# Target one-hots per window in one set of four slots, sources one group ahead

## The chip, the cores and the metric

The kernel runs on one core of a Trainium2 chip, as one program. The metric is the device time in microseconds (us), the median of several runs. The engines are TensorE (PE in the rows, PEld its weight loads), VectorE (DVE), ScalarE (ACT), GpSimd (POOL) and SyncE (SP), which here issues transfers. A "q" behind an engine's name in a row is its sequencer or queue. The granted clock (PEclk) is TensorE's clock as a share of its full speed.

## The reference

A graph network of four blocks on 3125 nodes with 96 features and 103125 edges, which come sorted by their target. Every block adds to x, each behind a layer norm and a ReLU.

```python
edge_index = jnp.stack([src, dst])
h = jnp.maximum(_layernorm(x, axis=-1), 0.0)
x = x + _L0_gnn_ref(h, edge_index)          # 10 steps of out = A_norm @ out * 0.9 + h * 0.1
h = jnp.maximum(_layernorm(x, axis=-1), 0.0)
x = x + _L1_gnn_ref(h, edge_index, edge_attr_64, ...)   # gated messages per edge, mean at the target
h = jnp.maximum(_layernorm(x, axis=-1), 0.0)
x = x + _L2_gnn_ref(h, edge_index, ...)     # two graph convolutions, unweighted sums
h = jnp.maximum(_layernorm(x, axis=-1), 0.0)
x = x + _L3_gnn_ref(h, edge_index, edge_weight, ...)    # two convolutions with edge weights
```

The sums over edges in blocks 0, 2 and 3 are products with dense 3125 x 3125 matrices: C, which counts the edges between two nodes, and W, which sums their weights. The stage in question makes C, its transpose CT and W from the edge list.

## The kernel before

`edge_ranges` makes tables of where each target's edges lie. `build_matrices` then makes the matrices. `propagate`, `gated_edges`, `residual_gcn` and `weighted_gcn` compute the four blocks. A barrier stands between the stages, so the next one starts when this one is through.

**Tiling.** 25 node tiles of 128 target nodes; a node tile is 16 windows of 8 targets; four windows are a group, so there are 100 groups and 400 windows. A window's edges lie in three or four chunks of 128 edges, one edge per partition. For each chunk TensorE multiplies a source one-hot S (128 edges by 128 values of the source's low bits) with a target one-hot M (128 edges by 200: 8 targets by 25 source tiles). S comes in three parts: plain (part 0, counts for C) and times the high and low part of the weight (parts 1 and 2, for W). A window is thus 9 or 12 products of 128x200 into its own PSUM bank; the four banks serve windows modulo 4. A group has a flag `past`: over 0, some window needs the fourth chunk; over 1, one needs still more (`one_more`), which does not occur in the traced run.

**Who does what for group g (b = g modulo 2).**

- SyncE, `store`: at the head of group g it waits for `s_made` (group g's one-hots), issues the load of the source table `sw` of group g+2 (line 428), and then stores each window of W when it is evacuated (line 443). After four groups it stores the C block of the node tile (line 445). All of this is one queue, in this order.
- GpSimd, `columns`: after `s_hot` it makes the target columns `kw` (lines 399, 405).
- VectorE, `group`: waits until group g-2 is through TensorE (`s_built`, line 513), then makes S part 0 (`sources`, line 477, increments `s_hot`), M (`targets`, line 483: one instruction for three chunks of four windows, and a shorter one ahead of it where `past` is over 0), and S parts 1 and 2 (`weighted`, line 489). The last one increments `s_made`. S and M have two buffers each, by b.
- TensorE, `node_tile`: waits for `s_made` once per group, and for the bank of each window (`s_evac`); multiplies (line 560). After window 1 of each node tile it transposes the previous tile's C block, 25 transposes (`turn`, line 578). Its loop (line 605) runs over four node tiles, six times, after one tile ahead of it.
- ScalarE: evacuates each window, C part at line 626 and W part at line 630, the latter when the store four windows back has landed; and the transposed blocks into CT (line 617).

`Wwin` (the W windows on their way out), and one of two C blocks, lie in the memory of the node features x, which is free at this time; their rows read `nodes_x`. The other C block is `build_Cblk`. Semaphores have head starts, so that the first groups need no waits: `s_built` of 8 (two groups) is one.

## Time and profile before

| what | before |
|---|---|
| median of 3 runs | 2752.81 us (2749.1 to 2752.83) |
| profiled execution | 2752.81 us |
| its span in the trace | 2751.1 us |
| TensorE busy over the span | 2261.1 us (82%), 18893 instructions |
| VectorE busy | 1608.0 us (58%), 3079 |
| ScalarE busy | 1379.8 us (50%), 2752 |
| GpSimd busy | 1072.4 us (39%), 1226 |
| mean granted clock | 0.776 |

The span is the time from the first to the last recorded instruction. An instruction's row gives its start, its duration and, in brackets, how long its engine sat idle before it and who released it. A merged row with a count has its first start and the time to its last end. "A <- B" in the table of waits means that A's engine stood idle until B ended. Starting an engine's next instruction may overlap the end of the one before.

### The profile page before, as it was taken

The page shows a single profiled execution, that of the slowest core. Times are in us where ns is not written, and L with a number is a line of the kernel's source. Part 1 is how long each engine was busy: PE and PEld are TensorE (multiplying, and loading weights), DVE is VectorE, ACT ScalarE, POOL GpSimd, SP SyncE. Part 2 cuts the span into 40 slices and gives each one's busy share as a digit, 9 for nine tenths or more (in the row PEclk, how much of TensorE's full clock was granted, in tenths as well). Part 3 has the DMA queues.
Part 4 walks back from the last instruction along what each step waited for, and adds up shares of the span by engine and source line. Part 5 has one row for each costly group of instructions (what it writes and reads, how often), then busy time and mean ns, then how long its engine had stood idle before and what let it go on. Part 6 is the DMA issues. An engine that isn't in the chain of part 4 may idle for free. (4 is left out here: it accounts for less than half of the span.)

```text
span 2751.1 us, 57201 instructions
## 1 busy us (share of the span) xinstructions
PE 2261.1 (82%) x18893; PEld 2126.8 (77%) x18894; DVE 1608.0 (58%) x3079; ACT 1379.8 (50%) x2752; POOL 1072.4 (39%) x1226
## 2 busy tenths in 40 slices
PE   2877787778999999968888888877888738869998
PEld 1777777668999999857777777777777738869998
DVE  7866677664444344566666666666666663465455
ACT  1665666542333333236555555555555533257686
POOL 2544444420000000067777777777777712200000
PEclk6999899978999999955555555555555559969999
DMA  1433343330000000154444444444444444086271
GB/s 58 140 119 112 116 122 119 116 106 1 2 2 2 2 2 2 44 152 115 109 115 109 117 108 116 109 116 108 116 109 115 110 159 165 2 355 245 72 287 43
DMA packets 182798, 283.01 MB, mean 103 GB/s; under 512 B 73811, under 2 KB 150614, under 8 KB 177206
## 3 DMA queue, kind: packets, MB, share of 16 engines
q1 hardware_dynamic: 143894, 200.51, 23.0%
q0 software_dynamic: 38688, 79.28, 11.2%
q8 instruction: 176, 2.88, 0.5%
q14 instruction: 40, 0.33, 0.0%
HBM read 210.54 MB, written 69.15 MB: 102 GB/s over the span
## 5 line engine op out<-in xcount | busy, mean ns | idle before, releaser
L1140 POOL DMA_INDIRECT layer_R<-source_terms,layer_srcs x800 | 781.4, 977 | 243.7 <-issue 243.7
L1372 PE MATMUL layer_zp<-layer_right,layer_left 96*128 96x192 f32 x1342 | 475.0, 540 | 168.1 <-DVE layer_left L1159 165.7
L1372 PEld LDWEIGHTS layer_zp<-layer_right,layer_left 96*128 96x128 f32 x1342 | 407.7, 330 | 184.9 <-DVE layer_left L1159 177.8
L931 PEld LDWEIGHTS layer_acc<-layer_U,graph_CT 128*128 128x128 f16 x6250 | 517.7, 98 | 28.3 <-issue 24.5
L931 PE MATMUL layer_acc<-layer_U,graph_CT 128*128 128x192 f16 x6250 | 521.8, 247 | 20.9 <-DVEq L780 20.9
L560 PE MATMUL build_win<-build_M,build_S 128*128 128x200 f16 x3948 | 389.1, 261 | 149.3 <-DVE build_S L489 121.5
L560 PEld LDWEIGHTS build_win<-build_M,build_S 128*128 128x128 f16 x3948 | 352.8, 102 | 180.7 <-issue 55.6
L1393 PEld LDWEIGHTS layer_acc<-layer_hot,layer_G 128*98 128x98 f32 x1648 | 259.8, 262 | 114.1 <-DVE layer_aggT L1213 113.9
L1393 PE MATMUL layer_acc<-layer_hot,layer_G 128*98 128x32 f32 x1648 | 276.0, 335 | 51.2 <-DVE layer_aggT L1213 51.2
L2130 PE MATMUL layer_acc<-layer_V,layer_turn 128*128 128x96 f32 x2500 | 287.8, 278 | 0.7 <-issue 0.7
L2130 PEld LDWEIGHTS layer_acc<-layer_V,layer_turn 128*128 128x128 f32 x2500 | 285.9, 195 | 0.9 <-issue 0.9
L1318 ACT ACTIVATE layer_y<-layer_R 128x1152 f32<-128x1152 f32 x135 | 156.3, 1158 | 236.8 <-DVE layer_R L1187 236.8
L1187 DVE TENSOR_TENSOR layer_R<-layer_zp,layer_R 128x1152 f32<-128x1152 f32 x135 | 182.4, 1351 | 144.5 <-DMA layer_R<-source_terms,layer_srcs 144.2
L1129 POOL IOTA layer_place<- 128x1 f32 x1 | 0.1, 137 | 589.4 <-POOLq L666 589.4
L1192 DVE SCALAR_TENSOR_TENSOR layer_z<-layer_R,layer_y 128x576 f32<-128x576 f32 (+1 forms) x136 | 102.8, 756 | 214.3 <-ACT layer_y L1325 214.3
L2058 ACT ACTIVATE layer_turn<-layer_ring 128x2048 f32<-128x2048 f32 x49 | 201.1, 4117 | 29.8 <-PE layer_acc L2130 29.8
L399 POOL TENSOR_TENSOR build_bases<-build_bases,build_stride 128x4 f32<-128x4 f32 x101 | 99.7, 987 | 262.3 <-DVE build_S L477 259.9
L785 DVE TENSOR_TENSOR layer_h<-layer_h,layer_acc 128x96 f32<-128x96 f32 x250 | 63.6, 254 | 217.8 <-ACT layer_h L865 217.2
L1312 ACT ACTIVATE layer_gate<-layer_z 128x480 f32<-128x480 f32 x135 | 77.5, 574 | 220.8 <-DVE layer_z L1194 220.8
L630 ACT ACTIVATE nodes_x<-build_win,edges_unscale 128x200 f32<-128x200 f32 x400 | 172.6, 432 | 24.9 <-DMA W_blocks<-nodes_x 24.5
L1987 DVE COPY layer_turn<-layer_ring 128x1152 f32<-128x1152 f32 x49 | 116.9, 2388 | 112.5 <-PE layer_acc L2130 112.3
L865 ACT ACTIVATE layer_h<-layer_acc 128x96 f32<-128x96 f32 x250 | 62.5, 250 | 209.4 <-PE layer_acc L931 209.4
(306 smaller groups left out, 2992.2 us busy)
## 6 DMA issues: line engine op xcount, KB each, us to landing
layer_ring<-W_blocks SPq DMA_DIRECT2D x41, 1600.0 KB, 7.5
W_blocks<-nodes_x SPq DMA_DIRECT2D x400, 100.0 KB, 1.7
layer_left<-in_attr SPq DMA_DIRECT2D x68, 384.0 KB
layer_C<-C_blocks SPq DMA_DIRECT2D x25, 800.0 KB, 19.1
layer_R<-source_terms,layer_srcs POOLq DMA_INDIRECT x800
C_blocks<-nodes_x SPq DMA_DIRECT2D x13, 800.0 KB, 5.0
C_blocks<-build_Cblk SPq DMA_DIRECT2D x12, 800.0 KB, 5.0
layer_rows<-target_rows SPq DMA_DIRECT2D x68, 96.0 KB
```

The costliest lines, as they stand in the source:

```text
L560: mm = pe.matmul(out, S[:, b, part, 2 * i + u, :, :].rearrange("p a z -> p (a z)"), M[:, b, u, i, :, :].rearrange("p a z -> p (a z)"), sta ...
L630: nc.scalar.activation(Wwin[:, u % 4, :], win[:, u % 4, WC:2 * WC], ACT.Copy, scale=unscale[:, :]).then_inc(s_evac, 1)
L931: mm = pe.matmul(acc[:, k % RING, 0:2 * D], CT[:, t, k * P:(k + 1) * P], U[:, cur, t, :, :].rearrange("p a f -> p (a f)"), start=(t == 0), ...
L1140: nc.gpsimd.indirect_dma_start(R[:, i, u, :], None, P_d, bass.IndirectOffsetOnAxis(ap=at_u, axis=0)).then_inc(s_R[i], 16)
L1187: nc.vector.tensor_tensor(R[:, i, 0:n, :], zp[h][:, 0:n, 0:D2], R[:, i, 0:n, :], ALU.add).then_inc(s_add, 1)
L1192: nc.vector.scalar_tensor_tensor(z[:, h, 0:n, D:], R[:, i, 0:n, D:D2], 0.0, y[:, h, 0:n, D:], ALU.max, ALU.add)
L1318: nc.scalar.activation(y[:, h, 0:n, :], R[:, i, 0:n, :], ACT.Abs).then_inc(s_abs, 1)
L1372: pe.matmul(out[u], left[:, i, u * P:(u + 1) * P], right[:, i, :], start=(u % 2 == 0), stop=False, skip_group_check=True)
L1393: mm = pe.matmul(acc[h][0:DG, 0:QW], G[:, h, u, :], hot[:, h, u, :], start=(u == 0), stop=(u == last))
L1987: nc.vector.tensor_copy(turn[:, u % RT, KA:, :], ring[:, s, :, KA:].rearrange("p d k -> p k d")).then_inc(s_turn2, 1)
L2058: nc.scalar.activation(turn[:, u % RT, 0:KA, :], ring[:, s, :, 0:KA].rearrange("p d k -> p k d"), ACT.Copy).then_inc(s_turn, 1)
L2130: mm = pe.matmul(acc[:, n % 4, 0:D], turn[:, (base + n) % RT, k, :], V[:, i, k, :], start=(k == 0), stop=(k == NT - 1))
```

## The change

The target one-hots M are made per window instead of per group, in one set of four slots (window modulo 4) instead of two sets. `kw` is laid out by window. The sources and weighted copies of group g+1 are made between the targets of group g: targets of window 0, sources of g+1, targets of window 1, first weighted copy, targets of window 2, second weighted copy, targets of window 3. The sources of g+1 wait for `s_built` of all windows of group g-1. `s_made` counts windows instead of groups, and TensorE waits for it at each window. GpSimd's columns are released by the first targets of the group before (`s_made`) instead of its sources. SyncE's load of the table waits for the first targets of the group. VectorE's loop has an inner loop over b, so its code holds one group instead of two; the tests for `past` are made per window. M now lies in the memory of x (its rows read `nodes_x`), and both C blocks are in `build_Cblk`.

```diff
-        kw = m.sb("kw", [P, 2, CH, GW, 2], F16)
+        kw = m.sb("kw", [P, 2, GW, CH, 2], F16)
         sw = m.sb("sw", [P, 2, PARTS, GT, 2], F16)
         words = spare[:, :, :].rearrange("p k f -> p (k f)")
-        CW = NP // 2
-        Wwin = words[:, CW:CW + 4 * WC].rearrange("p (r c) -> p r c", r=4)
-        M = m.sb("M", [P, 2, CH, GW, HALF, 2], F16)
+        MW = GW * CH * HALF
+        M = words[:, 0:MW].bitcast(F16).rearrange("p (i c a z) -> p i c a z", i=GW, c=CH, z=2)
+        Wwin = words[:, MW:MW + 4 * WC].rearrange("p (r c) -> p r c", r=4)
         S = m.sb("S", [P, 2, PARTS, GT, P // 2, 2], F16)
-        Cblk = [words[:, 0:CW].bitcast(F16).rearrange("p (k d) -> p k d", d=P), m.sb("Cblk", [P, NT, P], F16)]
...
-                pool.wait_ge(s_hot, g + 1)
+                pool.wait_ge(s_made, g * GW + GW + 1)
...
-                            sp.wait_ge(s_made, g + 1)
+                            sp.wait_ge(s_made, g * GW + 1 + 2 * GW)
...
             def sources(b, g):
 
                 dve.wait_ge(s_sw, g * 16 + 16)
-                nc.vector.tensor_tensor(S[:, b, 0, :, :, :], colsS[:, :, :].unsqueeze(1).to_broadcast(TILE),
-                                        sw[:, b, 0, :, :].unsqueeze(2).to_broadcast(TILE), ALU.is_equal).then_inc(s_hot, 1)
-
-            def targets(b, first, end):
-
-                shape = [P, (end - first) * GW, HALF, 2]
-                nc.vector.tensor_tensor(M[:, b, first:end, :, :, :].rearrange("p c i a z -> p (c i) a z"),
-                                        colsM[:, :, :].unsqueeze(1).to_broadcast(shape),
-                                        kw[:, b, first:end, :, :].rearrange("p c i z -> p (c i) z").unsqueeze(2).to_broadcast(shape),
-                                        ALU.is_equal)
-
-            def weighted(b, part):
-                return nc.vector.tensor_tensor(S[:, b, 1 + part, :, :, :], S[:, b, 0, :, :, :],
-                                               sw[:, b, 1 + part, :, :].unsqueeze(2).to_broadcast(TILE), ALU.mult)
+                nc.vector.tensor_tensor(S[:, bass.ds(b, 1), 0, :, :, :].rearrange("p o t a z -> p (o t) a z"),
+                                        colsS[:, :, :].unsqueeze(1).to_broadcast(TILE),
+                                        sw[:, bass.ds(b, 1), 0, :, :].rearrange("p o t z -> p (o t) z").unsqueeze(2).to_broadcast(TILE),
+                                        ALU.is_equal).then_inc(s_hot, 1)
+
+            def weighted(b, part, g):
+                if part == 0:
+                    dve.wait_ge(s_hot, g + 1)
+                nc.vector.tensor_tensor(S[:, bass.ds(b, 1), 1 + part, :, :, :].rearrange("p o t a z -> p (o t) a z"),
+                                        S[:, bass.ds(b, 1), 0, :, :, :].rearrange("p o t a z -> p (o t) a z"),
+                                        sw[:, bass.ds(b, 1), 1 + part, :, :].rearrange("p o t z -> p (o t) z").unsqueeze(2).to_broadcast(TILE),
+                                        ALU.mult)
+
+            def targets(b, i, w, past):
+
+                def onehots(first, end):
+                    shape = [P, end - first, HALF, 2]
+                    return nc.vector.tensor_tensor(
+                        M[:, i, first:end, :, :], colsM[:, :, :].unsqueeze(1).to_broadcast(shape),
+                        kw[:, bass.ds(b, 1), i, first:end, :].rearrange("p o c z -> p (o c) z").unsqueeze(2).to_broadcast(shape),
+                        ALU.is_equal)
+
+                dve.wait_ge(s_built, w + 1)
+                dve.sem_inc(s_taken, 1)
+                with dve.If(past > 0):
+                    onehots(FEW, CH)
+                onehots(0, FEW).then_inc(s_made, 1)
...
@@ -510,35 +523,35 @@
 
             def group(b, g):
 
-                dve.wait_ge(s_built, g * GW + GW)
-                dve.sem_inc(s_taken, 1)
-                sources(b, g)
                 past = group_over(dve, over, g)
-                dve.wait_ge(s_cols, g * NCOL + NCOL)
-                dve.sem_inc(s_taken, 1)
-                with dve.If(past > 0):
-                    targets(b, FEW, CH)
-                targets(b, 0, FEW)
-                dve.wait_ge(s_hot, g + 2)
-                weighted(b, 0)
-                weighted(b, 1).then_inc(s_made, 1)
-                with dve.If(past > 1):
-                    first, ends = group_range(dve, regs, g)
-                    for i in range(GW):
+                for i in range(GW):
+                    if i == 0:
+                        dve.wait_ge(s_cols, g * NCOL + NCOL)
+                    targets(b, i, g * GW + i, past)
+                    with dve.If(past > 1):
+                        first, ends = group_range(dve, regs, g)
                         with dve.If(ends[i] > first + (2 * i + CH)):
                             with dve.Fori(first + (2 * i + CH), ends[i], 1) as t:
                                 one_more(b, i, t)
-
-            dve.sem_inc(s_hot, 1)
+                    if i == 0:
+                        dve.wait_ge(s_built, g * GW + GW)
+                        sources(b * -1 + 1, g + 1)
+                    elif i < PARTS:
+                        weighted(b * -1 + 1, i - 1, g + 1)
+
+            sources(0, 0)
+            for part in range(PARTS - 1):
+                weighted(0, part, 0)
             with dve.Fori(0, NG // 2) as pair:
-                for b in range(2):
+                with dve.Fori(0, 2) as b:
                     group(b, pair * 2 + b)
...
-            pe.sem_inc(s_built, 2 * GW)
+            pe.sem_inc(s_built, GW)
+            pe.sem_inc(s_made, 2 * GW)
...
                     past = group_over(pe, over, g)
-                    pe.wait_ge(s_made, g + 1)
                     for i in range(GW):
                         w = g * GW + i
                         pe.wait_ge(s_evac, 2 * w + 1)
+                        pe.wait_ge(s_made, w + 1 + 2 * GW)
                         products(q % 2, i, range(FEW - 1))
                         with pe.If(past > 0):
                             products(q % 2, i, range(FEW, CH))
...
-                    act.wait_ge(s_built, j * WPT + u + 1 + 2 * GW)
-                    nc.scalar.activation(Cblk[b][:, :, u * WIN:(u + 1) * WIN],
+                    act.wait_ge(s_built, j * WPT + u + 1 + GW)
+                    nc.scalar.activation(Cblk[:, b, :, u * WIN:(u + 1) * WIN],
```

What stands on VectorE in a row, first before: a whole group, from its wait for TensorE (line 476 in this listing carries the wait of line 513) to the second weighted copy.

```order
L476 ISA [waits build_window_built]
L477 TENSOR_TENSOR build_S<-build_colsS,build_sw 128x1280 [waits build_source_columns_loaded]
L372 ISA
L372 TENSOR_LOAD build_tab
L373 ISA
L519 COMPARE_AND_BRANCH [waits build_target_columns_made]
L483 TENSOR_TENSOR build_M<-build_colsM,build_kw 128x800
L519 UNCONDITIONAL_BRANCH
L483 TENSOR_TENSOR build_M<-build_colsM,build_kw 128x2400
L522 REGISTER_ALU
L489 TENSOR_TENSOR build_S<-build_S,build_sw 128x1280 [waits build_source_onehots]
L489 TENSOR_TENSOR build_S<-build_S,build_sw 128x1280
```

After, the piece from the wait of the next group's sources to the targets of window 1:

```order
L476 ISA [waits build_window_built]
L477 ISA [waits build_source_columns_loaded]
L477 ISA
L477 TENSOR_TENSOR build_S<-build_colsS,build_sw 128x1280
L499 REGISTER_ALU
L501 COMPARE_AND_BRANCH [waits build_window_built]
L494 ISA
L494 TENSOR_TENSOR nodes_x<-build_colsM,build_kw 128x200
L501 UNCONDITIONAL_BRANCH
L494 ISA
L494 TENSOR_TENSOR nodes_x<-build_colsM,build_kw 128x600
```

The wait for TensorE and the table has moved in between the targets of two windows of one group: what stands behind it (line 494) is what TensorE's next window needs. The instruction with 2400 elements has become one with 600, and the two tests of `past` (lines 501 and 531) come with each window. The next piece, from the first weighted copy to the targets of window 2:

```order
L484 REGISTER_ALU
L485 ISA [waits build_source_onehots]
L485 TENSOR_TENSOR build_S<-build_S,build_sw 128x1280
L499 REGISTER_ALU
L501 COMPARE_AND_BRANCH [waits build_window_built]
L494 ISA
L494 TENSOR_TENSOR nodes_x<-build_colsM,build_kw 128x200
L501 UNCONDITIONAL_BRANCH
L494 ISA
L494 TENSOR_TENSOR nodes_x<-build_colsM,build_kw 128x600
```

One weighted copy stands ahead of each of the next two windows' targets. On TensorE, the second window of a group before:

```order
L560 MATMUL build_win<-build_M,build_S 128x200 x3
L560 MATMUL build_win<-build_M,build_S 128x200 [waits build_window_out]
L560 MATMUL build_win<-build_M,build_S 128x200 x5
L591 COMPARE_AND_BRANCH
L560 MATMUL build_win<-build_M,build_S 128x200 x3
L591 UNCONDITIONAL_BRANCH
```

and after:

```order
L573 MATMUL build_win<-nodes_x,build_S 128x200 x3
L573 MATMUL build_win<-nodes_x,build_S 128x200 [waits build_target_onehots,build_window_out]
L573 MATMUL build_win<-nodes_x,build_S 128x200 x5
L604 COMPARE_AND_BRANCH
L573 MATMUL build_win<-nodes_x,build_S 128x200 x3
L604 UNCONDITIONAL_BRANCH
```

The products now wait for the target one-hots at each window, where they waited only for the bank (`window_out`).

## Rows read from the trace of the kernel before

**Rows 1.** Busy time by stretch: us, engines, granted clock, DMA share, GB/s.

```profile
58.00:587.00 529.00, 421.56 (x4557) 389.98 (x4558) 379.78 (x426) 328.61 (x992) 241.52 (x297) 0.92 0.40 120
140.00:145.00 5.00, 1.68 (x21) 1.45 (x19) 5.00 (x7) 3.66 (x11) 2.48 (x4) 1.00 0.35 96
145.00:150.00 5.00, 5.00 (x42) 4.59 (x40) 2.42 (x3) 2.75 (x8) 2.23 (x3) 0.66 0.19 47
```

**Rows 2.** Waits from 58 to 590 us: us in total, times, longest.

```profile
PE build_win L560 <- DVE build_S L489: 121.5, 42, 42.9
...
DVE build_S L477 <- DMA build_sw<-edge_pairs: 81.0, 62, 3.2
```

**Rows 3.** Timeline, SyncE's queue, 188 to 206 us: start, us, instruction, count.

```profile
191.98 3.51 SPq L443 DMA_DIRECT2D W_blocks<-nodes_x  x4
196.48 0.57 SPq L428 DMA_DIRECT2D build_sw<-edge_pairs  x1
197.29 2.14 SPq L443 DMA_DIRECT2D W_blocks<-nodes_x  x4
199.62 0.33 SPq L445 DMA_DIRECT2D C_blocks<-nodes_x  x1
201.23 0.58 SPq L428 DMA_DIRECT2D build_sw<-edge_pairs  x1
```

**Rows 4.** The tile build_sw, 58 to 590 us: issue to landing.

```profile
DMA to landing us min/median/max: 2.2/2.3/4.2
```

**Rows 5.** Timeline, VectorE, 200 to 226 us.

```profile
204.88 0.82 DVE L477 TENSOR_TENSOR build_S<-build_colsS,build_sw 128x1280 f16<-128x1280 f16 x1 [2.34 <-DMA build_sw<-edge_pairs]
```

**Rows 6.** Timeline, TensorE, 153 to 170 us.

```profile
159.32 3.59 PE L560 MATMUL build_win<-build_M,build_S 128*128 128x200 f16 x24 [6.27 <-DVE build_S L489]
```

**Rows 7.** Line 605, 60 to 590 us: ns min/median/max.

```profile
L605 PEldq COMPARE_BRANCH  x6: 76/3477/3930, 151.8 to 584.7; - x6
```

**Rows 8.** Timeline of all engines, 164 to 176 us.

```profile
164.14 5.31 PE L560 MATMUL build_win<-build_M,build_S 128*128 128x200 f16 x60
...
166.40 0.34 ACT L626 ACTIVATE build_Cblk<-build_win 128x200 f16<-128x200 f32 x1 [0.38 <-PE build_win L560]
166.61 0.83 DVE L477 TENSOR_TENSOR build_S<-build_colsS,build_sw 128x1280 f16<-128x1280 f16 x1 [7.36 <-PE build_win L560]
...
167.48 1.41 DVE L483 TENSOR_TENSOR build_M<-build_colsM,build_kw 128x2400 f16<-128x2400 f16 x1
...
168.81 1.57 DVE L489 TENSOR_TENSOR build_S<-build_S,build_sw 128x1280 f16<-128x1280 f16 x2
...
170.52 3.32 PE L560 MATMUL build_win<-build_M,build_S 128*128 128x200 f16 x36 [1.06 <-DVE build_S L489]
```

**Rows 9.** Groups by form, VectorE, 58 to 590 us: busy, mean ns.

```profile
L483 DVE TENSOR_TENSOR build_M<-build_colsM,build_kw 128x2400 f16<-128x2400 f16 x99 | 139.2, 1406 | 3.7 <-issue 1.2
...
L483 DVE TENSOR_TENSOR build_M<-build_colsM,build_kw 128x800 f16<-128x800 f16 x29 | 16.6, 573 | 0.4
```

**Rows 10.** Timeline, TensorE, 280 to 292 us.

```profile
286.43 1.56 PE L578 MATMUL build_tp<-build_ident,nodes_x 128*128 128x128 f16 x25
287.83 4.35 PE L560 MATMUL build_win<-build_M,build_S 128*128 128x200 f16 x45
```

**Rows 11.** Timeline of all engines, 40 to 60 us: the stage's start.

```profile
54.09 0.83 DVE L477 TENSOR_TENSOR build_S<-build_colsS,build_sw 128x1280 f16<-128x1280 f16 x1 [4.12 <-DMA build_sw<-edge_pairs]
...
56.54 1.59 DVE L489 TENSOR_TENSOR build_S<-build_S,build_sw 128x1280 f16<-128x1280 f16 x2
...
58.19 2.18 PE L560 MATMUL build_win<-build_M,build_S 128*128 128x200 f16 x12 [42.93 <-DVE build_S L489]
```

**Rows 12.** Timeline of all engines, 585 to 588 us: the stage's end.

```profile
586.07 0.33 ACT L626 ACTIVATE nodes_x<-build_win 128x200 f16<-128x200 f32 x1
586.31 0.43 ACT L630 ACTIVATE nodes_x<-build_win,edges_unscale 128x200 f32<-128x200 f32 x1
```

**Rows 13.** Line 533, 60 to 590 us: ns min/median/max.

```profile
L533 DVEq COMPARE_BRANCH  x49: 50/56/56, 69.5 to 579.1; - x49
```

More of the change, by code:

```diff
@@ L338, in build_matrices @@
         Sx = m.sb("Sx", [P, PARTS, P], F16)
-        rowh = Cblk[0][:, 0, :]
+        rowh = Cblk[:, 0, 0, :]
         win = m.ps("win", [P, 4, 512])
@@ L402, in columns @@
                 for odd in range(2):
-                    pairs = kw[:, b, :, :, :].rearrange("p c (i o) z -> p i o c z", o=2)[:, :, odd, :, :]
+                    pairs = kw[:, b, :, :, :].rearrange("p (i o) c z -> p i o c z", o=2)[:, :, odd, :, :]
                     at = bases[:, b, :].rearrange("p (i o) -> p i o", o=2)[:, :, odd]
@@ L445, in store @@
                 sp.dma_start(C_d[bass.ds(j, 1), :, :].rearrange("o p c -> p (o c)"),
-                             Cblk[b].rearrange("p k d -> p (k d)")).then_inc(s_cst[b], 16)
+                             Cblk[:, b, :, :].rearrange("p k d -> p (k d)")).then_inc(s_cst[b], 16)
             sp.wait_ge(s_tab, 16)
@@ L496, in one_more @@
                 dve.reg_add(more, more, 1)
-                nc.vector.tensor_tensor(kx[:, :], key[:, bass.ds(t, 1)], bases[:, b, i:i + 1], ALU.subtract).then_inc(s_xstep, 1)
+                nc.vector.tensor_tensor(kx[:, :], key[:, bass.ds(t, 1)], bases[:, bass.ds(b, 1), i], ALU.subtract).then_inc(s_xstep, 1)
                 nc.vector.tensor_copy(wx[:, 0:1], weight[:, bass.ds(t, 1)]).then_inc(s_xstep, 1)
@@ L560, in products @@
                         mm = pe.matmul(out, S[:, b, part, 2 * i + u, :, :].rearrange("p a z -> p (a z)"),
-                                       M[:, b, u, i, :, :].rearrange("p a z -> p (a z)"),
+                                       M[:, i, u, :, :].rearrange("p a z -> p (a z)"),
                                        start=(u == 0 and part == 0), stop=(u == FEW - 1 and part in (0, PARTS - 1)),
@@ L577, in turn @@
                     for k in range(first, end):
-                        mm = pe.transpose(tp[:, g, k - first, :], Cblk[b][:, k, :], ident[:, :])
+                        mm = pe.transpose(tp[:, g, k - first, :], Cblk[:, b, k, :], ident[:, :])
                     mm.then_inc(s_tp, 1)
```

1 line of the change is left out of this document (added).

## The prediction

> **What bounds the kernel now.** I read the strips by stage first. The change touches only the stage that builds the matrices, so I need that stretch alone: it runs from about 58 to 587 us, and no engine fills it. TensorE is busy 422 of 529 us, VectorE 380, ScalarE 329, GpSimd 242, at a granted clock of 0.92 [rows 1]. Measured from TensorE's first window product at 58.19 [rows 11] to the last evacuation at 586.07 [rows 12] it takes 527.9 us for 100 groups of four windows, 5.28 us each.
>
> The table of waits comes next, since none of the engines is full. TensorE waits for VectorE's weighted one-hots, 121.5 us in 42 waits of which 42.9 is the stage's start, and VectorE waits 81.0 us in 62 waits for the small table of source columns (sw) [rows 2]. The queue of SyncE says why that table is late. SyncE stores each window and, in between, asks for the table. After four window stores it issues the C block, and only 1.6 us after that the next table: 199.62 to 201.23 [rows 3]. A table lands in 2.3 us (median) [rows 4], but this one, issued behind the 800 KB block, woke VectorE only at 204.88 [rows 5], 3.65 us after its issue. From then VectorE needs its whole group before TensorE may begin: sources, 0.87 us later the targets, 1.33 us later the two weighted copies of 1.57 us together, 3.8 us in all [rows 8].
>
> The third thing is a gap of 6.27 us in TensorE's row at 159.32 [rows 6]. Its own loop branch (line 605) takes 3.5 us in the median, in six executions [rows 7]; five of them return to the loop's head. VectorE is next released by TensorE at 166.61 [rows 8], 13.6 us after TensorE stopped at 153.05 (159.32 minus 6.27).
>
> **What the change does to the order of waits.** Before, VectorE may start group g+1 when group g-1 is through TensorE, and TensorE works on group g meanwhile: one whole group in hand. After, the four slots of M are shared by all groups. The targets of a window wait for the same slot's window four earlier, which costs nothing; but the sources of group g+1 stand in VectorE's order between the targets of window 0 and window 1 of group g, and they wait until all windows of group g-1 are through. Behind that wait in VectorE's order are the targets of windows 1, 2 and 3, for which TensorE now waits one by one. So TensorE has one window in hand when it finishes a group.
>
> **The new path through a group**, from the end of a group's last product to the end of the next group's:
> - waking: ScalarE and VectorE are released by the same product and start at 166.40 and 166.61 [rows 8]. With about 0.1 for ScalarE's own start and no more for one further register instruction I take 0.3 us.
> - sources, to the start of the targets: 0.87 (166.61 to 167.48) [rows 8].
> - targets of one window. The trace has no such size; it has 2400 elements at 1.406 us and 800 at 0.573 [rows 9]. A line through both gives 0.521 us per 1000 elements and 0.157 fixed, so 0.47 us for the 600 of a window and 0.26 for 200. Bounds: one quarter of the 2400 form, 0.35, if the fixed part vanished, and 0.573. I take 0.47, between close points.
> - VectorE to TensorE: 0.06 (58.13 to 58.19) [rows 11]. So window 1 starts 1.70 us in.
> - windows 2 and 3: each needs a weighted copy and a target. Neighbours overlap by 0.08 (167.48 plus 1.41 against 168.81) [rows 8]; 0.39 plus 0.75 is 1.14, twice 2.28. TensorE's window of nine products, 3.32/4 or 0.83 us [rows 8], fits within each.
> - the last window: 0.83.
>
> Together 4.81 us. In the groups with a fourth chunk (29 of about 100 by the counts) [rows 9] three targets are 0.18 longer and the last window takes 1.06 (60 products in 5.31) [rows 8]; less the 0.11 that the skipped branch leaves idle it is 5.47. Mean 5.0.
>
> Of VectorE's added busy time (three more fixed parts a group, 0.47 us or 47 us in all) only what is in this path counts. The tests for the rare cases are now made per window; VectorE's sequencer can do them while a weighted copy runs, and the loop branch at line 533 took 0.056 us [rows 13]. I cost them at nothing; without that cover eight branches of 0.056 would be 0.4 us a group, or 40 us.
>
> Per node tile of four groups: 20.0 us; plus the 25 transposes, 1.40 us (286.43 to 287.83) [rows 10], which fall between windows 1 and 2 and delay the end by 0.8 (1.70, 0.83, 1.40 and twice 0.83 are 5.59); plus the late table. SyncE stores the last window about 0.8 us after its product (evacuation ends 0.67 after it starts [rows 12]), issues C at 1.4 and the table at 3.0, so it lands at 6.65, where VectorE wants it at 5.9 in a group of nine and 6.6 in one of twelve: 0.4 on average (0 to 1.4). Other tables are issued about 2.2 us after a group and land at 4.5, ahead of 5.1. Tile: 21.2 us.
>
> Sum: 25 tiles are 530.0, less 1.2 for the first, which has neither transposes nor C before it: 528.8. Five returns of the loop: 13.6 us as before instead of about 6.6, so 34 more; the wait for the branch is not made shorter. 562.8 in all. The start is earlier: sources, both weighted copies and one window's targets end 2.7 us after 54.09, so TensorE begins at 56.9 instead of 58.19 [rows 11]. The stage ends at 619.7 instead of 586.1, 33.6 us later. SyncE, ScalarE and GpSimd are less pressed than before; SyncE's group without C is 4.0 us (four stores 2.14, then the table), below 5.0. Moving C's blocks and M in memory changes no size. Everything after the stage is unchanged. The profiled execution took 2752.81 us at a span of 2751.1, and it is itself the median of the three runs. Forecast: **2786 us**.
>
> The row on sizes and a rule of the skill differ. By the Trainium skill, VectorE: DVE Perf Modes, section on the TRN2 errata, an instruction costs 58 cycles plus its elements over the mode's factor, and many small tiles each pay the fixed part. Estimated from that page, 600 elements at factor 2 would be 0.37 us, which is rival 2 below. The rows put the fixed part at 0.157 us, so I keep 0.47.
>
> **Rivals.**
> 1. *Faster.* The chain before also has a cost that mine replaces: the whole 3.8 us behind a late table, and slow products after it. After an idle stretch of 3.3 us in 140 to 145 the granted clock was 0.66 in the next 5 us [rows 1]. If one window's targets cost 0.37, waking 0.2, and the late table nothing, the tile is 21.2 less 1.2, 0.4 and 0.4: 19.2. The stage is then 517 us and the kernel about 2740. It decides at a tile of 19.7 us. Against it: all those links are hard waits in one engine's order. 13%.
> 2. *No change.* Targets of 0.37 us alone, close to their lower bound, shorten the tile by four times 0.3 to 20.0, and the kernel by 28 us to about 2757, within what can be told from 2753. For it only that the trace has no instruction of this size. 8%.
> 3. *The clock falls.* TensorE now idles up to 0.9 us before window 1 and 0.3 before 2 and 3, more with a late table. Half clock is 1.8 us per window of twelve (3.59 for two) [rows 6] against 1.06. If that happens after each late table, two windows in path, the cost is 24 times 1.5, 36 us on top: 2822; if in every group, near 2900. For it: rows 1. Against: the gaps there were over 3 us. 9%.
> 4. *Code loading on VectorE.* TensorE's 3.5 us branch [rows 7] shows what a return can cost; VectorE's loop now returns once per group rather than once per two. Price if it did: 100 times 3.5 us, partly covered, 3000 us or more. Against: its present return takes 0.056 us [rows 13], and the body becomes shorter. 1%. The Trainium skill, Runtime: NRT & Kernel Launch, section on instruction fetch, says that a taken branch whose target is outside the fetched pages stalls until the page is there. By that rule TensorE's long body stalls and VectorE's short one does not, and both traced branches agree.
>
> **Numbers.** Forecast 69%, with its own range of 2765 to 2812. The bounds all at once (0.35 to 0.573 for the targets, 0 to 1.4 for the late table) put the tile between 19.4 and 23.4; half the way to each, 20.3 to 22.3, times the 23.75 tiles that the five long first groups leave, gives that range. About 0.2% (5.5 us) is what can be told from no change. Slower: 69 plus 9 plus 1, 79%; same 8%; faster 13%. The range for eight in ten takes in most of case 2 and the first price of case 3: 2758 to 2824.
>
> **What would show it.** Right: VectorE's new target group has 400 instructions of 600 elements at 0.47 us plus about 115 of 200 at 0.26; TensorE waits for the targets, not the weighted copies, at nearly every window 1; VectorE's sources wait mostly for TensorE instead of the table; groups 4.8 to 5.5 us apart; the wait of ScalarE for stores goes to nothing. Wrong: groups under 4.7 us apart, a target of 0.37 us or less, waits for the table that stay at 80 us, or a clock below 0.8.

## The result and the profile after

The changed kernel takes 2804.35 us (2797.25 to 2809.6, 4 runs) against 2752.82 us (2749.1 to 2759.36, 4 runs) before: ratio 1.018, 95% interval 1.0163 to 1.0199. The forecast was 2786 us, 33.6 us slower. It came out 51.5 us slower: the sign as forecast, the size short by 18 us, and a good part of it from a step that the forecast had costed at nothing. One run further down, the profiled execution of experiment 11, took 7083 us at a mean granted clock of 0.447 where the five others took 2674 to 2683; it is left out there, and its trace is not read.

The profiled execution took 2801.44 us with a span of 2799.7. The strip of the stage, to be read beside the first line of [rows 1] (columns: stretch, its length, busy us and instruction count of PE, PEld, DVE, ACT and POOL, granted clock, DMA share, GB/s):

```profile
58.00:640.00 582.00, 456.59 (x4565) 353.25 (x4564) 411.72 (x813) 334.69 (x995) 134.48 (x297) 0.97 0.36 110
```

No engine fills the stage, and the clock rose from 0.92 to 0.97. The first and the last rows of the stage, which answer to [rows 11] and [rows 12]:

```profile
56.48 3.83 PE L573 MATMUL build_win<-nodes_x,build_S 128*128 128x200 f16 x22 [41.55 <-DVE nodes_x L494]
...
637.35 0.34 ACT L639 ACTIVATE build_Cblk<-build_win 128x200 f16<-128x200 f32 x1 [0.46 <-PE build_win L573]
```

From 56.48 to 637.35 it is 580.9 us, where 562.8 were forecast and 527.9 it took before. The waits in it (A <- B: total us, times, longest), for [rows 2], from 55 to 640 us:

```profile
PEld build_win L573 <- DVE nodes_x L494: 189.0, 300, 5.4
PE build_win L573 <- DVE nodes_x L494: 149.5, 170, 41.5
DVE nodes_x L494 <- PE build_win L573: 67.8, 72, 3.1
DVE build_S L477 <- PE build_win L573: 52.5, 41, 5.4
DVE nodes_x L494 <- issue: 21.0, 27, 1.1
DVE build_S L477 <- DMA build_sw<-edge_pairs: 17.2, 13, 2.0
```

TensorE now waits for targets: its weight loads (PEld) do so 300 times for 400 windows. VectorE's waits for the table fell from 81.0 us to 17.2. The groups of VectorE's instructions, for [rows 9]:

```profile
L494 DVE TENSOR_TENSOR nodes_x<-build_colsM,build_kw 128x600 f16<-128x600 f16 x400 | 186.3, 466 | 63.4 <-PE build_win L573 54.2 <-issue 9.0
...
L494 DVE TENSOR_TENSOR nodes_x<-build_colsM,build_kw 128x200 f16<-128x200 f16 x116 | 30.0, 259 | 25.6 <-PE build_win L573 13.6 <-issue 12.0
```

Counts and durations (466 and 259 ns) are those forecast. One whole group of nine products a window, in VectorE's order, is where the missing time first shows:

```profile
185.66 0.83 DVE L477 TENSOR_TENSOR build_S<-build_colsS,build_sw 128x1280 f16 x1 [0.18 <-issue]
186.40 0.46 DVE L494 TENSOR_TENSOR nodes_x<-build_colsM,build_kw 128x600 f16<-128x600 f16 x1
186.79 0.82 DVE L485 TENSOR_TENSOR build_S<-build_S,build_sw  x1
187.52 0.48 DVE L494 TENSOR_TENSOR nodes_x<-build_colsM,build_kw 128x600 f16<-128x600 f16 x1
187.92 0.83 DVE L485 TENSOR_TENSOR build_S<-build_S,build_sw  x1
188.68 0.46 DVE L494 TENSOR_TENSOR nodes_x<-build_colsM,build_kw 128x600 f16<-128x600 f16 x1
189.85 0.47 DVE L494 TENSOR_TENSOR nodes_x<-build_colsM,build_kw 128x600 f16<-128x600 f16 x1 [0.72 <-PE build_win L573]
190.55 0.83 DVE L477 TENSOR_TENSOR build_S<-build_colsS,build_sw 128x1280 f16 x1 [0.23 <-issue]
```

From sources to sources it is 4.89 us. Up to 188.68 VectorE runs without a gap. Then the targets of window 3 (188.68) and those of the next window 0 (189.85) lie 1.17 us apart, though the first last only 0.46; and the sources come 0.70 later, though nothing but 0.47 us of targets stands between. The row puts the gap of 0.72 down to TensorE. But all that these targets wait for is the group's columns from GpSimd and the products of the window that used the same slot before, the window 0 whose targets were made at 185.01. The timelines of TensorE and GpSimd have these products, ahead of window 1's, and these columns:

```profile
185.54 0.98 PE L573 MATMUL build_win<-nodes_x,build_S 128*128 128x200 f16 x9 [0.56 <-DVE nodes_x L494]
186.92 0.98 PE L573 MATMUL build_win<-nodes_x,build_S 128*128 128x200 f16 x9 [0.41 <-ACT build_Cblk L639]
...
186.79 1.28 POOL L405 TENSOR_TENSOR build_kw<-edges_key,build_bases 128x16 f16<-128x16 f32 x2 [0.25 <-POOL build_bases L399]
```

The products were done at 186.52 and the columns at 188.07, both well before 189.85, so neither TensorE nor GpSimd held the targets up. What VectorE's sequencer does between the two groups fits the gap (columns: engine, instruction, count, duration in ns min/median/max):

```profile
L546 DVEq FUSED_REGOPS  x99: 204/204/208, 59.9 to 630.8; - x99
...
L372 DVEq TENSOR_LOAD <-build_tab x99: 283/290/904, 60.1 to 631.1; - x99
...
L501 DVEq COMPARE_BRANCH  x398: 50/56/67, 57.8 to 634.9; - x199
...
L531 DVEq COMPARE_BRANCH  x399: 56/56/63, 57.1 to 635.2; - x200
...
L618 PEldq COMPARE_BRANCH  x6: 76/3898/3994, 167.0 to 637.1; - x6
```

Once a group stand the register work at the head of the inner loop over `b` (L546, 0.204 us) and the load of the flag `past` (L372, 0.290). With each window come the two tests of the flag (L501, L531). They fill the gap at the loop's head; which of them is its cause is what the experiments ask. The last row is TensorE's own loop, as slow to return as in [rows 7].

Three kinds of groups show where the time went. The figures are means of the distance from one group's sources to the next ones in VectorE's timeline, 96 of the stage's 99 distances (the first three left out). The last of the groups with transposes, in node tile 24, is counted as plain; each of the five with a return has transposes too. The forecast's numbers are the prediction's: a mean group of 5.0, which its tile of 21.2 has three times beside one of 6.2, and 13.6 for a return.

| group | number | before | forecast | after |
|---|---|---|---|---|
| plain | 73 | 4.61 | 5.0 | 5.31 |
| with transposes | 18 | 6.40 | 6.2 | 6.28 |
| with the return of TensorE's loop | 5 | 11.53 | 13.6 | 12.02 |

After against before: 73 times 0.70 is 51 us, 18 times -0.12 is -2, 5 times 0.49 is 2. That is 51 of the 51.5 us.

### The profile page after: what moved, and what is told of

It reads as the page before. It is cut to its first block and busy times, and to the rows that moved or that the text cites. A ratio compares the mean times of both kernels' runs of the same rounds, so it can differ in the third digit from the quotient of the medians.

```text
span 2799.7 us, 60298 instructions
## 1 busy us (share of the span) xinstructions
PE 2296.9 (82%) x18893; PEld 2089.4 (75%) x18894; DVE 1640.8 (59%) x3469; ACT 1384.3 (49%) x2752; POOL 963.8 (34%) x1226
## 5 line engine op out<-in xcount | busy, mean ns | idle before, releaser
L573 PE MATMUL build_win<-nodes_x,build_S 128*128 128x200 f16 x3948 | 425.8, 256 | 165.8 <-DVE nodes_x L494 149.5
L573 PEld LDWEIGHTS build_win<-nodes_x,build_S 128*128 128x128 f16 x3948 | 317.6, 100 | 268.8 <-DVE nodes_x L494 189.0
L639 ACT ACTIVATE build_Cblk<-build_win 128x200 f16<-128x200 f32 x400 | 135.8, 340 | 253.6 <-PE build_win L573 249.7
L494 DVE TENSOR_TENSOR nodes_x<-build_colsM,build_kw 128x600 f16<-128x600 f16 (+1 forms) x516 | 206.9, 419 | 89.0 <-PE build_win L573 67.8
L399 POOL TENSOR_TENSOR build_bases<-build_bases,build_stride 128x4 f32<-128x4 f32 x101 | 44.6, 442 | 423.6 <-DVE nodes_x L494 421.2
```

The costliest lines, as they stand in the source:

```text
L494: return nc.vector.tensor_tensor(M[:, i, first:end, :, :], colsM[:, :, :].unsqueeze(1).to_broadcast(shape), kw[:, bass.ds(b, 1), i, first: ...
L573: mm = pe.matmul(out, S[:, b, part, 2 * i + u, :, :].rearrange("p a z -> p (a z)"), M[:, i, u, :, :].rearrange("p a z -> p (a z)"), start= ...
L639: nc.scalar.activation(Cblk[:, b, :, u * WIN:(u + 1) * WIN], win[:, u % 4, 0:WC].rearrange("p (d k) -> p k d", d=WIN), ACT.Copy, scale=0.5 ...
```

## The experiments

Every run has the kernel before as its neighbour on the same chip. Ratios are to that neighbour (median 2747.30 us in the first four, 2739.51 in the next four, 2746.46 in the last three), and ratios are what is compared. A theory's range in us was set for a kernel before of about 2752.8, so where it matters a ratio is also given as a time at 2752.8.

**1. VectorE's inner loop written out.** The order of VectorE's instructions, the waits and the slots stay; `b` becomes a constant, and the loop returns every second group.

```diff
-                with dve.Fori(0, 2) as b:
+                for b in range(2):
```

> The changed kernel with VectorE's inner loop over b unrolled: the loop body holds two groups again, nothing else differs. Theory A: part of the extra time is the sequencer of VectorE at the loop's head (back branch, register setup, table load), which is not hidden as I had costed it: groups of nine take 4.89 us where the inner loop returns and 5.16 where the outer one does as well, against 4.81 worked out. Then the unrolled body brings both to 4.8 to 4.9, and the kernel to 2780 to 2792. Theory B: the targets of window 0 come late because of TensorE, as the wait is labelled in the trace: then nothing changes, 2798 to 2808.

Measured: 2781.42 us, ratio 1.0133 (1.0104 to 1.0161), or 2789 at 2752.8: theory A. The plain groups fell from 5.31 to 4.95 us (73 times 0.36, 26 us; the returns took 3 back). What bounds a group now is seen in VectorE's timeline:

```profile
226.02 0.83 DVE L477 TENSOR_TENSOR build_S<-build_colsS,build_sw 128x1280 f16<-128x1280 f16 x1 [0.81 <-PE build_win L573]
226.76 0.48 DVE L494 TENSOR_TENSOR nodes_x<-build_colsM,build_kw 128x600 f16<-128x600 f16 x1
227.17 0.81 DVE L485 TENSOR_TENSOR build_S<-build_S,build_sw 128x1280 f16<-128x1280 f16 x1
227.91 0.46 DVE L494 TENSOR_TENSOR nodes_x<-build_colsM,build_kw 128x600 f16<-128x600 f16 x1
228.29 0.81 DVE L485 TENSOR_TENSOR build_S<-build_S,build_sw 128x1280 f16<-128x1280 f16 x1
229.02 0.92 DVE L494 TENSOR_TENSOR nodes_x<-build_colsM,build_kw 128x600 f16<-128x600 f16 x2
230.68 0.83 DVE L477 TENSOR_TENSOR build_S<-build_colsS,build_sw 128x1280 f16<-128x1280 f16 x1 [0.74 <-PE build_win L573]
```

Window 3's targets and the next window 0's run back to back (x2 at 229.02), and the sources wait for TensorE, as the forecast's path has it: 226.02 to 230.68 is 4.66 us against the 4.81 worked out. The load of the flag and the tests are still there, and the gap ahead of window 0's targets, which stood in all 99 groups, is left in 14; so neither of them makes it alone, and what went is the loop over `b` with its registers. Plain groups were 0.36 us longer by that loop, and are 0.34 longer than before by what is left of the change. That this rest is the path above all is read from the wait of 0.74 and was not measured apart. How much the edit gave back depends on the measure: 0.0047 of 0.018 by the ratios (13 us, a quarter of the slowdown), 18 us by the spans (2781.3 against 2799.7), 23 us by the stage's last evacuation (614.21 against 637.35).

**2. All targets first.** In the changed kernel the four windows' targets stand together ahead of the next group's sources and weighted copies.

```diff
-                    if i == 0:
-                        dve.wait_ge(s_built, g * GW + GW)
-                        sources(b * -1 + 1, g + 1)
-                    elif i < PARTS:
-                        weighted(b * -1 + 1, i - 1, g + 1)
+                dve.wait_ge(s_built, g * GW + GW)
+                sources(b * -1 + 1, g + 1)
+                for part in range(PARTS - 1):
+                    weighted(b * -1 + 1, part, g + 1)
```

> The changed kernel, but all four windows' targets of group g stand ahead of the next group's sources and weighted copies, instead of these standing between the targets. Theory A: the pace is set by the chain from the end of a group through sources, targets 1, weighted, targets 2, weighted, targets 3 to the last product. With this order three windows are ready when TensorE ends a group, VectorE's own work of about 4.0 to 4.3 us a group sets the pace, a tile takes 18 to 19 us, and the kernel 2720 to 2745, faster than before. Theory B: the smaller target instructions and the single set of M are what costs: then at most 20 us come back, 2780 to 2800.

Measured: 2807.55 us, ratio 1.0236 (1.0207 to 1.0265). Both theories were wrong, and this was the run that taught most. In VectorE's timeline the targets, each of 0.47 us, follow every 0.70:

```profile
192.15 0.47 DVE L494 TENSOR_TENSOR nodes_x<-build_colsM,build_kw 128x600 f16<-128x600 f16 x1 [0.19 <-issue]
192.86 0.47 DVE L494 TENSOR_TENSOR nodes_x<-build_colsM,build_kw 128x600 f16<-128x600 f16 x1 [0.25 <-issue]
193.56 0.47 DVE L494 TENSOR_TENSOR nodes_x<-build_colsM,build_kw 128x600 f16<-128x600 f16 x1 [0.23 <-issue]
194.35 0.47 DVE L494 TENSOR_TENSOR nodes_x<-build_colsM,build_kw 128x600 f16<-128x600 f16 x1 [0.31 <-issue]
194.93 0.82 DVE L477 TENSOR_TENSOR build_S<-build_colsS,build_sw 128x1280 f16 x1
195.94 1.56 DVE L485 TENSOR_TENSOR build_S<-build_S,build_sw  x2 [0.18 <-DVE build_S L477]
198.00 0.47 DVE L494 TENSOR_TENSOR nodes_x<-build_colsM,build_kw 128x600 f16<-128x600 f16 x1 [0.50 <-issue]
```

"issue" is time in which the engine waited for nothing that the profile shows. So the row names nobody who held these instructions up; by the distance between neighbours, two tests, their branches and the wait of one window take VectorE's sequencer 0.70 us. Experiment 5 tests this. In the interleaved order a sources or weighted instruction between two windows' targets hides that; here nothing does. A plain group takes 5.5 to 6.2 us (mean 5.80), and VectorE's idle time down to "issue" is 72.3 us in 250 places.

**3. The kernel before with four small targets.** Only the size of the targets is changed.

```diff
-                shape = [P, (end - first) * GW, HALF, 2]
-                nc.vector.tensor_tensor(M[:, b, first:end, :, :, :]...
+                shape = [P, end - first, HALF, 2]
+                for i in range(GW):
+                    nc.vector.tensor_tensor(M[:, b, first:end, i, :, :], ...
```

> The kernel before, with the target one-hots made by four instructions of 600 elements (and four of 200 where needed) instead of one of 2400 (and one of 800); buffers, waits and order as before. It adds 0.47 us of VectorE time to a group, 47 us in all, and nothing else. Theory A: in the kernel before VectorE's group stands behind a late table in most groups, so that a good part shows: 2765 to 2790. Theory B: VectorE is one group ahead and hides it: 2750 to 2760.

Measured: 2756.93 us, ratio 1.0033 (1.0016 to 1.005), 9 us more than its neighbour, 2762 at 2752.8, which lies between the two ranges, nearer theory B's. Three more fixed parts a group are 47 us of busy time, and a fifth of that reaches the end: VectorE's plain group went from 4.61 to 4.67 us, while its waits for the table fell from 81.0 to 49.7. The fixed parts are mostly absorbed by waits, as the forecast took them to be off the path.

**4. The kernel before with the C store behind the next table.**

```diff
+            def store_C(j, b):
...
+                    if u == 0 and not first:
+                        store_C(j - 1, 1 - b)
...
-                sp.dma_start(C_d[bass.ds(j, 1), :, :]...
```

> The kernel before, with the C block of a tile issued behind the next tile's first source table instead of ahead of it. Theory A: the table that comes late behind the C block is what the groups before wait for (81 us of waits for the table in all); it now lands 2 us earlier once per tile, and 20 to 40 us go: 2715 to 2735. Theory B: the tile is limited by the sum of what the queue of SyncE and ScalarE have to do, and the wait only moves to the window stores: 2745 to 2757.

Measured: 2733.03 us, ratio 0.9946 (0.9929 to 0.9963), or 2738 at 2752.8, 3 us above theory A's range. The groups with transposes, which are those of the late table [rows 3], fell from 6.40 to 5.09 us (18 times 1.31 is 24 us), but the five returns grew from 11.53 to 13.57, 10 us back: 14 net. VectorE's waits in this run:

```profile
DVE build_S L484 <- PE build_win L567: 82.0, 32, 10.8
DVE build_S L484 <- DMA build_sw<-edge_pairs: 30.1, 46, 1.7
```

The waits for the table fell by 51 us, and those for TensorE rose from 58.1 to 82.0. The order in this queue of transfers was worth 0.5%; the trace of before had it in [rows 3] to [rows 5].

**5. Targets first, tests once a group.** As experiment 2, with the inner loop written out and the flag tested once for the four windows instead of twice for each.

```diff
-                for i in range(GW):
-                    ...
-                    targets(b, i, g * GW + i, past)
-                    with dve.If(past > 1):
+                with dve.If(past > 1):
...
+                with dve.If(past < 2):
+                    with dve.If(past > 0):
+                        for i in range(GW):
+                            targets(b, i, g * GW + i, True)
+                    with dve.If(past < 1):
+                        for i in range(GW):
+                            targets(b, i, g * GW + i, False)
```

> All four windows' targets ahead of the next group's sources, as in e3_targets_first, but with VectorE's loop body of two groups, and with the tests of the flag made once per group instead of once per window (a copy of the four windows' instructions for each value of the flag). Theory A: e3_targets_first was bound by VectorE's sequencer, 0.70 us from target to target and 0.3 to 0.5 at the loop's head, so that groups of nine and of twelve took the same 5.5 and 5.9 us. Then the targets now follow each other at about 0.4, groups of nine fall to 4.0 to 4.5 us, and the kernel to 2705 to 2745. Theory B: one set of M makes VectorE and TensorE wait for each other in this order whatever the sequencer does: 2785 or more.

Measured: 2721.7 us, ratio 0.9927 (0.9904 to 0.995): theory A. In VectorE's timeline the four targets now stand as one row of 1.62 us, 0.38 apart:

```profile
281.52 1.62 DVE L494 TENSOR_TENSOR nodes_x<-build_colsM,build_kw 128x600 f16<-128x600 f16 x4 [0.26 <-PE build_win L578]
283.05 0.83 DVE L477 TENSOR_TENSOR build_S<-build_colsS,build_sw 128x1280 f16<-128x1280 f16 x1
```

Against experiment 2 the same arithmetic in the same order takes 3% less: 1.31 us a plain group (5.80 to 4.49). This is for both edits together, the loop over `b` written out and the fewer tests. With few tests the one set of four slots is faster than the kernel before.

**6. Without the second weighted copy.** The changed kernel leaves out the copy with the low part of the weight. Part 2 of S is then zero in one buffer and stays the first group's in the other, so the low part of the weights in W is not right; the products are as many as before.

```diff
-                    elif i < PARTS:
+                    elif i < PARTS - 1:
...
+            nc.vector.memset(S[:, 1, 2, :, :, :], 0.0)
```

> The changed kernel without the second weighted copy of each group (part 2 of S is made for the first group only, so the low part of the weights is left out). Theory A: the chain from one group's end through sources, targets, weighted copies to the last product sets the pace; 0.75 us leave it, but the step between targets 2 and 3 then rests on the sequencer's 0.70 us instead of 1.14, so 0.4 to 0.5 us a group: 2745 to 2765 beside about 2797 for the changed kernel on the scale of these runs. Theory B: the pace is set by the queue of SyncE or by ScalarE, as in the kernel before: 2790 to 2800.

Measured: 2784.88 us, ratio 1.0161 (1.0141 to 1.0181), 0.002 or 5 us below the changed kernel, 2797 at 2752.8, with intervals that overlap; by the spans (2783.7 against 2799.7) it is 16 us. A path of 4.81 us with 0.74 us (a copy less the overlap) taken out of it would have given back some 70 us, and theory A, which left the step to the sequencer's 0.70, 40 to 50. VectorE's timeline:

```profile
186.92 0.87 DVE L494 TENSOR_TENSOR nodes_x<-build_colsM,build_kw 128x600 f16<-128x600 f16 x2
189.39 0.47 DVE L494 TENSOR_TENSOR nodes_x<-build_colsM,build_kw 128x600 f16<-128x600 f16 x1 [1.59 <-PE build_win L574]
190.04 0.83 DVE L477 TENSOR_TENSOR build_S<-build_colsS,build_sw 128x1280 f16 x1 [0.18 <-issue]
```

The last targets of the group are done at 187.79, and those of the next one start at 189.39; plain groups fell only from 5.31 to 5.11. Here the outer loop returns as well; ahead of 185.01 in the changed kernel, where it does too, the gap was 1.07. By kind of return, the median gap at the loop's head grew from 0.72 to 1.27 us where only the inner loop returns and from 0.99 to 1.53 where both do. These 0.54 to 0.55 us took most of the copy's 0.74 back: the copy had been the cover of sequencer work. This is my reading; how the sequencer's work divides between tests, register work and waits was not measured apart. The time lies in theory B's range, but not for its reason: from 185.06 to 190.04 VectorE's row holds a whole group, and its only long gap is this one.

**7. The late C store and TensorE's loop over two tiles.** The kernel before, with experiment 4's edit and

```diff
-            with pe.Fori(0, NT // 4) as four:
-                for u in range(4):
-                    node_tile(four * 4 + 1 + u, (1 + u) % 2, True)
+            with pe.Fori(0, NT // 2) as two:
+                for u in range(2):
+                    node_tile(two * 2 + 1 + u, (1 + u) % 2, True)
```

> The kernel before with the late C store (e5_late_C_store, 2733), and with TensorE's loop over two node tiles instead of four, so half the code and 12 executions of the loop branch instead of 6. Theory A: the branch's 3.5 us is the loading of the loop's head, which no longer lies in the engine's memory; half the body is still too long, and each return costs the same: seven more of about 6 us, 2755 to 2780. Theory B: half the body stays loaded, the branch falls to below 0.3 us and the five stalls go: 2700 to 2712.

Measured: 2675.64 us, ratio 0.9766 (0.9747 to 0.9785), below every range written. TensorE's loop branch, for [rows 7]:

```profile
L612 PEldq COMPARE_BRANCH  x12: 76/208/212, 113.3 to 510.6; - x12
```

And the stage's strip:

```profile
58.00:512.00 454.00, 391.02 (x4554) 367.71 (x4553) 379.69 (x425) 325.17 (x992) 236.43 (x297) 0.99 0.45 137
```

The branch returns twice as often and takes 0.208 us instead of 3.5. The five groups with a return fell from 13.57 us (experiment 4) to 5.60, 40 us. The rest lies in the plain groups, 4.56 to 4.37 us (14 us): the granted clock over the stage is 0.99 against 0.95 in experiment 4, and TensorE's busy time 391.0 us against 411.5 for the same products. A stop of 6 us had left slow products behind it: in the trace of before the granted clock is 0.50 from 159 to 161 us, behind the stop of 6.27, and 0.71 in the next two. The queue that brings instructions moved 100 packets (1.64 MB) where it moved 176 (2.88 MB) before. That the long branch is a wait for instructions is read from these packets and from its going with half the body; no row shows the wait itself.

**8. Experiments 4 and 5 together.**

> e6_tests_per_group with the late C store of e5_late_C_store. Theory A: with VectorE's own time as the pace, the table behind C is again the wait of one group per tile; 10 to 20 us below e6_tests_per_group. Theory B: TensorE and VectorE have enough in hand, no difference beyond 5 us.

Measured: 2710.36 us, ratio 0.9888 (0.9867 to 0.9909), 11 us below experiment 5: theory A. The groups with transposes went from 6.25 to 4.71 us (28 us); the plain ones grew from 4.49 to 4.70 (15 us back).

**9. The changed kernel with TensorE's loop over two tiles**, the edit of experiment 7.

> The changed kernel with TensorE's loop over two node tiles instead of four. Theory A: what goes is the idle time at the five returns alone; in the changed kernel the returning group takes 12.0 us and a group without return 5.0 to 5.2, so 5 times 6.9 = 35 us: ratio 1.018 less 0.013 = 1.005 (1.001 to 1.009), still not faster than before. Theory B: it gains the 57 us that the same edit gained behind the late C store: 0.997 (0.993 to 1.000). Either way, if the step I missed (VectorE's sequencer) is the cause of the rest, the groups of nine stay at 4.9 and 5.2 us.

Measured: 2760.24 us, ratio 1.0048 (1.0033 to 1.0063): theory A. Returns went from 12.02 to 6.11 us (30 us), groups with transposes from 6.28 to 5.78 (9 us), and the plain ones stayed, 5.31 to 5.27 us, at a granted clock of 1.00. So a plain group is bound neither by the clock nor by a return; VectorE's waits put down to "issue" ahead of targets are now 33.4 us in 46 places, and the waits for the table are 4.5 us. Of the two loops the change made one worse and left the other, which was worth more.

**10. Targets first, tests once a group, late C store, TensorE's loop over two tiles.**

> Targets first, tests once per group, C store behind the next table, and TensorE's loop over two node tiles. Theory A: the returning group of that kernel takes 9.2 us and the others 4.45, so 5 times 4.75 = 24 us less: ratio 0.989 less 0.009 = 0.980 (0.977 to 0.983), no better than the unchanged order with the same two edits (0.977). Theory B: the full 57 us as there: 0.968 (0.964 to 0.972), then the set of four slots with few tests is the best of all.

Measured: 2658.99 us, ratio 0.9673 (0.9649 to 0.9696), the fastest of all: theory B. The strip of the stage:

```profile
58.00:500.00 442.00, 393.58 (x4571) 356.98 (x4569) 411.32 (x815) 327.09 (x1001) 120.00 (x301) 1.00 0.47 143
```

The plain groups are 4.37 us as in experiment 7, those with transposes 4.37 instead of 4.99, the returns 4.58 instead of 5.60. VectorE is busy 411 of 442 us, the most of any engine. Neither the transposes nor a return stop it any more; that its slots come free window by window is the likely reason, not tested apart.

**11. The kernel before with only TensorE's loop over two tiles.**

> The kernel before with only TensorE's loop over two node tiles. Theory A: the two edits add up; with both it was 0.9766, with the late C store alone 0.9946, so this alone is 0.982 (0.979 to 0.985), 49 us below. Theory B: the returns' idle time alone, 5 times the 6.3 us in TensorE's row at 159.32 plus some, 35 to 42 us: 0.986 (0.985 to 0.9875), and the rest of the 57 us came from the pair.

Measured: 2681.06 us (2673.51 to 2682.54, five runs), ratio 0.975 (0.9724 to 0.9776). The gain is at least as large as with the late C store (0.9766), so both theories were wrong: the late store adds nothing measurable once the return is short, and the two gains do not add up. Why the late table stops mattering then stays open.

## Why the forecast held, and which step missed

- *Start:* 56.9 forecast, 56.48 measured.
- *The targets:* 0.47 and 0.26 us forecast from the line through [rows 9], 0.466 and 0.259 measured. This decided rivals 1 and 2: the value of 0.37, estimated from the Trainium skill (VectorE: DVE Perf Modes, section on the TRN2 errata), fails against the measured 0.466. The same section says that this row under-predicts a single instruction and gives about 150 cycles as the measured fixed term; an estimate from that, 150 and 300 cycles at 0.96 GHz, is 0.47 us, which agrees. That a fixed part makes many small instructions dear, the same section's rule, agrees with the trace.
- *The path of a group:* 4.81 us forecast; with the inner loop written out plain groups are mostly 4.62 to 4.70, those with the fourth chunk 5.38 where 5.47 was forecast (experiment 1). Right as a mechanism, 0.1 to 0.2 too long; which link is shorter than I took was not worked out.
- *The step that failed:* "I cost them at nothing", of the tests per window and the loop's return. The bound beside it, eight branches of 0.056 us or 0.4 us a group, had the right size for the wrong reason. The branch rows alone are short, but the sequencer needs 0.70 us a window for tests and wait where nothing covers it (experiment 2), and 1.17 us from window 3's targets to the next window 0's at the head of the loop over `b`. From one row of 0.056 us, [rows 13], I read that the whole head is cheap; the row under it in the trace of before, the register work of the same line, is 80 ns, against 204 after. Measured: 0.36 us a plain group for the loop over `b` (experiment 1), 26 us. It was put in the forecast as a price "without that cover" and then not weighed in the sum. The Trainium skill, Advanced Engine Details and Errata, section Control Flow Timing, has 108 ns for a compare-and-branch; the recorded rows, 50 to 56 ns, do not agree. Here only the spacing between neighbours tells the whole price.
- *Transposes and late table:* 6.2 forecast, 6.28 measured. VectorE's waits for the table fell from 81.0 to 17.2 us.
- *Returns:* 13.6 forecast, 12.02 measured, 8 us in all the other way. The stage's error by groups is 73 times 0.31 plus 18 times 0.08 less 5 times 1.58, 16 us. The sum also took 34 us for the returns, as 13.6 in place of about 6.6; in place of its own 6.2 they are 37, so its terms add up to 3 us more than its 562.8. Measured at the stage, 18.1 us were missing. That the time lies within the range is luck in part: a step left out (26 us) was set off by a path taken too long and by returns taken too dear, where 26 us on top of 2786 alone are 2812, the edge of the range.
- *Rival 3, the clock:* wrong. TensorE's short stops before each window left it at 0.97 over the stage, above the 0.92 of before.
- *Rival 4, code loading on VectorE:* no return took longer than 0.063 us. A slow return on TensorE was taken as given, "the wait for the branch is not made shorter"; it is the largest cost that the experiments found, 2.5% or some 65 us (experiment 11). With half the body the stall fell from 3.5 us to 0.208, and in the changed kernel from 3.9 to 0.208; the rule of the Trainium skill, Runtime: NRT & Kernel Launch, section on instruction fetch, that a taken branch whose target is outside the fetched pages stalls, agrees.

What the forecast named as signs came: TensorE waits for targets at 300 windows, ScalarE's waits for stores fell to 1.9 us, plain groups lie 4.9 to 5.8 us apart but for one. "VectorE's sources wait mostly for TensorE" came in part: 52.5 us of those waits against 17.2 for the table, but the group of 4.89 us shown above is timed by VectorE's own row, its sources held only by "issue" (0.23).

## What to carry to other kernels

Before a long instruction is cut into short ones under run-time tests, work out the sequencer's time per piece beside the engine's: read the spacing of neighbours, not the branch's row, and put the tests where one decides for many pieces. A loop branch that takes microseconds in a trace is a cost by itself, and half the body is a cheap thing to try. When a wait is removed, look at which group of the period took it over; two edits on one period (a queue's order, a loop's return) need not add up.

## What was not expected of the hardware

- Four targets of 0.47 us take 1.62 us in a row without tests, and 2.67 us (192.15 to 194.82) with two tests and a wait at each.
- An idle gap that the profile put down to TensorE (0.72 us ahead of window 0's targets) stood where VectorE's sequencer was at work and TensorE had been done for 3 us; leaving out a copy made the gap longer by some 0.55 us, and writing the loop out closed it.
- TensorE's loop branch is 3.5 us with four tiles in the body and 0.208 with two, not half. Each long return was also followed by products at a lower clock: experiment 4's stage has 20 us more of TensorE's busy time than experiment 7's for the same products.
